# Feed-forward chunks on one core: the next chunk's rows turned a tile sooner, the first gate tile ahead of two down tiles, batch 0 of attention prepared three tiles sooner

## The edit

Rows of the next chunk get their statistics earlier (in most chunks during the chunk before), are normalized behind hidden tile 2, turned at tile 4 instead of 5, and split into `xh`, `xl` or, in every second chunk, into `xah`, `xal`, which lie in `qst`. At a chunk's start TensorE makes the first gate and up tile, then the last two down tiles of the chunk before (one before the change). In the last chunk down tile 2 moves behind the last gate tile. The steps that prepare batch 0 for attention are placed anew by the tables at the top. The last chunk is stored in two halves. The loops over chunks of the second feed-forward are written out. The split of the projection weights is spread over chunks 0 and 1. The chunk 1 rows of attention are normalized at (3, 5). The core of the diff:

```diff
 
-FIRST_X_AT = (2, 3)
-FIRST_PROJECT_AT = [(2, 4), (2, 5), (3, 1)]
-FIRST_V_AT = (3, 0)
-FIRST_HIGH_AT = [(3, 0), (3, 2)]
-FIRST_MIDDLE_AT = [(3, 1), (3, 3)]
-FIRST_KV_AT = [(2, 4), (2, 5), (2, 5), (3, 0), (3, 1)]
-FIRST_Q_AT = [(3, 1), (3, 1), (3, 1), (3, 2), (3, 3)]
-SECOND_NORMALIZE_AT = [(0, 0), (0, 1)]
+FIRST_X_AT = (2, 0)
+FIRST_PROJECT_AT = [(2, 1), (2, 2), (2, 3)]
+FIRST_V_AT = (3, 5)
+FIRST_HIGH_AT = [(2, 4), (3, 0)]
+FIRST_MIDDLE_AT = [(3, 0), (3, 2)]
+FIRST_KV_AT = [(2, 2), (2, 2), (2, 2), (2, 4), (3, 0)]
+FIRST_Q_AT = [(2, 5), (2, 5), (2, 5), (3, 1), (3, 2)]
+PROJECTIONS_ACT_AT = [(0, 3), (0, 4), (1, 1)]
+PROJECTIONS_POOL_AT = [(1, 1), (1, 2), (1, 5)]
...
@@ -410,11 +416,16 @@
                     write(b + 1, Q_TILE + 1)
             max_rows(B - 1, 3)
 
-            with sp.Fori(0, B) as c:
-
+            def store(first, count):
+                sp.dma_start(out_rows[:, first:first + count, :], X[:, first:first + count, :]).then_inc(stored, 16)
+
+            for c in range(B - 1):
                 sp.wait_ge(x_done, PRIMED + 2 * B * X_PER_CHUNK + X_PER_CHUNK * (c + 1))
-                sp.dma_start(out_rows[:, tiles(c, 0, NT), :], X[:, tiles(c, 0, NT), :]).then_inc(stored, 16)
-            sp.wait_ge(stored, 16 * B)
+                store(c * NT, NT)
+            for p in range(X_PER_CHUNK):
+                sp.wait_ge(x_done, PRIMED + (3 * B - 1) * X_PER_CHUNK + p + 1)
+                store((B - 1) * NT + 2 * p, 2)
+            sp.wait_ge(stored, 16 * (B + 1))
 
 
...
                         last = pe.transpose(tr_bank[k][:, P * t:P * t + P], src[:, t, P * k:P * k + P], ident[:, :])
                     last.then_inc(xT_ready, 1)
 
-            def hidden(acc, m, low, x=None):
+            def hidden(acc, n, m, low, x=None):
+                high_part, low_part = x_parts(n)
                 for k in range(KC):
                     if x is not None:
                         pe.wait_ge(xl_done, KC * x + k + 1)
                     cols = slice(P * m, P * m + P)
...
                     transpose_v(0, tr_bank[0])
                 if at == FIRST_PROJECT_AT[2]:
-                    project_qkv(0, 2, tr_bank[1])
+                    pe.wait_ge(raw_done[0], 1)
+                    project_qkv(0, 2, tr_bank[0])
 
             def chunk(stage, c, following, low, gated=0):
 
                 n = c + (B if stage else 0)
-                late = stage == 0 and c == B - 2
+                early = stage > 0 or c == 1
                 for i in range(HT):
                     if i >= gated:
                         gate_up(n, i, low, order(stage, c) if i == 0 else None)
-                    if i == 0 and not (isinstance(c, int) and c == 0):
-                        down(n - 1, HT - 1, low)
-                    if i == 2 and isinstance(n, int) and n == 0:
+                    if i == 0 and c > 0:
+                        for kt in range(HT - (1 if stage and c == 1 else 2), HT):
+                            down(n - 1, kt, low)
+                    if i == 2 and n == 0:
                         pe.wait_ge(wTl_done, len(GU_PARTS) + 3)
-                    if stage == 0 and (i < 3 or i == HT - 1):
+                    if stage == 0 and i < 3:
                         first_batch((c, i))
-                    if i == HT - 1 and following is not None and not late:
+                    if i == 4 and following is not None and early:
                         transpose_x(order(stage, c + 1))
-                    if i >= 2:
+                    if i == HT - 1 and following is None:
+                        down(n, 2, low)
+                    if i >= 2 and not (i == 4 and following is None):
                         down(n, i - 2, low, PRIMED + X_PER_CHUNK * (c + stage * B) if i == 2 else None)
-                    if stage == 0 and 3 <= i < HT - 1:
+                    if stage == 0 and i >= 3:
                         first_batch((c, i))
-                    if i == HT - 1 and late:
+                    if i == 4 and following is not None and not early:
                         transpose_x(order(stage, c + 1))
-                    if i == HT - 1:
-                        down(n, HT - 2, low)
+                if following is None:
+                    down(n, HT - 2, low)
 
             def find_low():
...
                     dve.wait_ge(rstd_done, n + 1)
-                    dve.wait_ge(xT_ready, KC * n)
+                    if to is xn:
+                        dve.wait_ge(xT_ready, KC * n)
                 dve.tensor_scalar(to[:, t, :], X[:, tiles(c, t, 1), :].rearrange("p a c -> p (a c)"),
                                   mean[:, t:t + 1], rstd[:, t:t + 1], ALU.subtract, ALU.mult).then_inc(xn_done, 1)
...
                         dve.tensor_tensor(part[:, 2, :], rot, part[:, 1, :], ALU.subtract).then_inc(ql_done[Q_TILE], 1)
 
                 def first_batch(c, i):
-                    if c == 1 and i in (2, 4):
-                        for t in (i - 2, i - 1):
-                            tile_stats(0, t)
-                    if (c, i) == (1, 4):
-                        aggregate(FIRST)
-                    if (c, i) == (2, 1):
+                    if (c, i) == (1, 1):
+                        dve.wait_ge(x_done, PRIMED + X_PER_CHUNK)
+                        row_stats(FIRST, 0)
+                    if (c, i) == (1, 3):
+                        row_sums(FIRST, 0)
+                    if (c, i) == (1, 5):
                         for t in range(NT):
                             normalize_tile(FIRST, 0, t, xa)
-                    if (c, i) == FIRST_X_AT:
-                        low_x(FIRST, xah, xal)
+                    if (c, i) == (2, 1):
+                        row_stats(order(0, B - 1), B - 1)
+                        row_sums(order(0, B - 1), B - 1)
                     for step, at in enumerate(FIRST_Q_AT):
                         if (c, i) == at:
                             first_q(step)
-                    if (c, i) == (3, 4):
+                    if (c, i) == (3, 3):
                         row_stats(B + 1, 1)
...
                 def chunk(c, following, first=False):
                     n = c + base
                     nx = None if following is None else order(stage, c + 1)
-                    before = not isinstance(c, int) or c > 0
-                    late = stage == 0 and c == B - 2
+                    ahead = (stage == 0 and c == 0) or (stage > 0 and c < B - 2)
                     hidden(n, 0)
-                    if before:
-                        for p in range(2):
-                            add_down(stage, c - 1, p)
+                    for p in range(2 if c > 0 else 0):
+                        add_down(stage, c - 1, p)
+                        if p == 0 and stage == 0 and (c, 0) == FIRST_X_AT:
+                            low_x(FIRST, xah, xal)
                     hidden(n, 1)
                     if first:
                         dve.wait_ge(low_read, 4)
                         dve.tensor_reduce(low_rows[:, :], low_parts[:, :], AX.X, ALU.max).then_inc(low_rows_done, 1)
                         find_low()
-                    if following is not None and not late:
                         row_stats(nx, following)
                         row_sums(nx, following)
                     if stage == 0:
                         first_batch(c, 1)
                     hidden(n, 2)
-                    if late:
-                        row_stats(nx, following)
-                        row_sums(nx, following)
+                    if following is not None and not first:
+                        normalize(nx, following)
                     if stage == 0:
                         first_batch(c, 2)
                     hidden(n, 3)
-                    if following is not None and not late:
+                    if first:
                         normalize(nx, following)
+                    elif ahead:
+                        row_stats(nx + 1, c + 2)
                     if stage == 0:
                         first_batch(c, 3)
                     hidden(n, 4)
-                    if late:
-                        normalize(nx, following)
+                    if following is not None:
+                        low_x(nx, *x_parts(n + 1))
+                    if first:
+                        row_stats(nx + 1, c + 2)
+                    elif ahead:
+                        row_sums(nx + 1, c + 2)
                     if stage == 0:
                         first_batch(c, 4)
                     hidden(n, 5)
-                    if following is not None:
-                        low_x(nx)
-                    if stage == 0 and c == 1:
-                        row_sums(FIRST, 0)
+                    if first:
+                        row_sums(nx + 1, c + 2)
                     if stage == 0:
                         first_batch(c, 5)
 
                 if stage == 0:
                     chunk(0, 1, first=True)
-                if stage:
-                    with dve.Fori(1, B - 1) as c:
```

(118 more changed lines are left out.)

6 lines of the change are left out of this document (3 added, 3 removed).

## The computation

```python
def _qlinear(x, wq, scale):
    W = (wq.astype(jnp.float32) - ZERO_POINT) * scale[:, None]
    return jnp.einsum('bsd,hd->bsh', x, W)
...
gate = jax.nn.silu(_qlinear(x, wq_gate, s_gate))       # 256 -> 704
return _qlinear(gate * _qlinear(x, wq_up, s_up), wq_down, s_down)
...
x = L0_attn_x
x = x + 0.5 * ffn(_layernorm(x))
x = x + attn(_layernorm(x), Wq, Wk, Wv, Wproj)
x = x + 0.5 * ffn(_layernorm(x))
```

## Baseline

| what | before |
|---|---|
| time, median of 3 runs | 403.85 us (401.44 to 404.28) |
| profiled execution, its own time | 406.99 us |
| its span | 405.2 us |
| TensorE busy | 350.5 us (87%) |
| VectorE busy | 277.6 us (69%) |
| GpSimd busy | 216.1 us (53%) |

### Its profile

One profiled execution on the slowest core, in us unless ns is written; L12 is line 12 of the kernel. 1 busy time (PEld: TensorE's weight loads), 2 busy tenths in 40 slices (PEclk: granted clock), 3 DMA queues, 4 the chain that ended last, 5 costly groups with the idle time before them and its releaser, 6 DMA issues.

```text
span 405.2 us, 6752 instructions
## 1 busy us (share of the span) xinstructions
PE 350.5 (87%) x2360; PEld 236.3 (58%) x2375; DVE 277.6 (69%) x570; ACT 214.0 (53%) x385; POOL 216.1 (53%) x252
## 2 busy tenths in 40 slices
PE   1787999999377777999889998999999999898991
PEld 1776878787244433554465544654464588676781
DVE  4864589868668775588767887788863355868632
ACT  2657244556212665676646776476656834343450
POOL 6128265568904689277792887822223333535451
PEclk9999899999769697999999999999999999999996
DMA  8900000013551435115342053411000000101011
GB/s 263 287 2 1 0 2 0 14 41 106 188 161 26 145 105 157 27 45 182 106 157 58 25 173 104 157 40 42 3 1 4 2 1 2 52 2 52 0 54 55
DMA packets 24307, 28.79 MB, mean 71 GB/s; under 512 B 5072, under 2 KB 20432, under 8 KB 24272
## 3 DMA queue, kind: packets, MB, share of 16 engines
q1 hardware_dynamic: 24272, 28.33, 23.2%
HBM read 13.44 MB, written 11.53 MB: 62 GB/s over the span
## 4 chain that ended last, share of the span: by engine, by line
PE 29%; POOL 20%; DVE 12%; issue 6%; ACT 6%; DMA 4%; SPq 3%; POOLq 0%; another core or an unknown queue 0%; DVEq 0%; ACTq 0%
PE bank L424 7%; PE bank L662 5%; POOL hl L1392 5%; PE bank L426 4%; DMA q_swap<-q_raw 4%; DVE mneg L975 4%; PE bank L647 3%; POOL parts L1374 3%; POOL q_swap L1376 3%; PE bank L428 3%; PE bank L618 3%; POOL xn L1355 3%; POOL q_swap L1379 3%; ACT pT L1235 3%; SPq L373 2%
## 5 line engine op out<-in xcount | busy, mean ns | idle before, releaser
L975 DVE TENSOR_REDUCE mneg<-bank 128x1 f32<-128x384 f32 (+3 forms) x176 | 106.7, 635 | 41.0 <-PE bank L623 38.1
L1235 ACT ACTIVATE pT<-bank 128x512 f32<-128x512 f32 x160 | 90.1, 594 | 43.0 <-PE bank L647 42.8
L1392 POOL TENSOR_TENSOR hl<-hf,hh 128x512 fp32r<-128x512 f32 (+1 forms) x48 | 64.7, 1350 | 76.0 <-ACT hh L1171 75.9
L618 PE MATMUL bank<-kst,qst 96*128 96x128 bf16 (+3 forms) x256 | 65.2, 313 | 11.1 <-DMA qst<-expand 7.1
L424 PE MATMUL bank<-xh,guh 128*128 128x512 f32 x176 | 71.6, 407 | 2.0 <-DVE hf L864 1.8
L1441 POOL TENSOR_SCALAR_AFFINE_SELECT pT<-pT 128x512 f32<-128x512 f32 x64 | 39.6, 635 | 56.0 <-ACT pT L1235 56.0
L426 PE MATMUL bank<-xl,guh 128*128 128x512 f32 x176 | 69.4, 394 | 0.0
L647 PE MATMUL bank<-qst,kst 99*128 99x512 bf16 (+3 forms) x256 | 62.0, 307 | 7.2 <-ACT pT L1235 3.6
L864 DVE SCALAR_TENSOR_TENSOR hf<-bank,s_gu,sg 128x512 f32<-128x512 f32 (+1 forms) x48 | 35.7, 746 | 37.4 <-ACT sg L1163 18.5
L424 PE MATMUL bank<-dh,hh 128*128 128x256 f32 (+1 forms) x192 | 51.5, 301 | 8.0 <-POOL hl L1392 7.7
L1171 ACT ACTIVATE hh<-hf 128x512 fp32r<-128x512 f32 (+1 forms) x48 | 30.1, 630 | 48.7 <-DVE hf L864 41.4
(11 more groups left out here) (140 smaller groups left out, 528.2 us busy)
## 6 DMA issues: line engine op xcount, KB each, us to landing
qst<-expand SPq DMA_DIRECT2D x16, 384.0 KB, 4.0
expand<-parts SPq DMA_DIRECT2D x12, 384.0 KB, 3.0
q_swap<-q_raw SPq DMA_DIRECT2D x24, 128.0 KB, 2.4
expand<-parts SPq DMA_DIRECT2D x12, 256.0 KB, 3.2
out_dram<-X SPq DMA_DIRECT2D x4, 512.0 KB, 3.2
X<-L_attn_x_dram SPq DMA_DIRECT2D x1, 1536.0 KB, 9.3
expand<-parts SPq DMA_DIRECT2D x12, 128.0 KB, 3.2
kst<-expand SPq DMA_DIRECT2D x4, 384.0 KB, 3.7
```

The costliest lines, as they stand in the source:

```text
L618: pe.matmul(acc[:, keys * a:keys * a + keys], qst[0:QROWS, 4 * g + h, P * j:P * j + P], kst[0:QROWS, b % 2, g, 0:keys], start=(a == 0), st ...
L975: dve.tensor_reduce(mneg[:, g % 2, heads[0]:heads[-1] + 1, j], acc[:, 0:keys * len(heads)].rearrange("p (a k) -> p a k", k=keys), AX.X, AL ...
L1235: act.activation(pT[:, g % 2, i, :], p_bank[w % P_BANKS][:, :], ACT.Exp, scale=float(HD) ** -0.5).then_inc(exp_done, 1)
L1392: pool.tensor_tensor(hl[0:rows, i, :], hf[0:rows, i % 2, :], hh[0:rows, i, :].bitcast(F32), ALU.subtract).then_inc(hl_done, 1)
```

## Expected

The prediction took TensorE's standing still as the bound: waits for the queries' read and GpSimd's low parts, and a falling clock. Gains of 6.5, 1, 3 and 1.5 us, less 0.3, gave 392 us, between 387 and 398.

## Measured

| what | before | changed |
|---|---|---|
| median of 22 runs | 405.43 us (401.44 to 408.88) | 401.81 us (399.39 to 408.30) |
| profiled execution, its own time | 406.99 us | 400.86 us |
| its span | 405.2 us | 399.0 us |

The account below looks back on a forecast made before the run.

Parts of the forecast that it names:

- the first feed-forward and its hand-over to attention: Up to the start of attention: 6.5 us from a sooner queries' read, say 1 us from the second rows' low part.
- The path of batch 0: Before attention: query parts written near 94.3 us, read near 100, first score near 105 to 106; first feed-forward ends near 101.
- What sets the start of attention: At the hand-over: a chain of DMAs, not work, bounds it; some 4 us of wait stays, 6.5 us are gained.
- The wait for the second rows' low part: At the start of attention: TensorE's 1.1 us wait goes, as those rows are normalized ahead; say 1 us gained.
- Attention: In its drain, ahead of the last heads: VectorE's added row statistics cost 0.3 us.
- The second feed-forward: There a gate tile ahead of two down tiles covers most of TensorE's 2.6 and 1.6 us waits: 3 us gained.
- The tail: At the end: cover for the last down tile from the one moved, and a halved last store: 1.5 us together.
- The other side: Busy VectorE takes statistics, low parts and query steps late, delaying every hidden tile: 409 us; slower by over 1%: 0.02.

## Review

### Why the prediction was wrong

It said faster, by 12 us, to 392 (387 to 398), with 0.92 on a gain of over 1%; measured were 401.8, 3.6 us less than before, or 0.8%. The direction held, the size was off by three times. The main cause: the first feed-forward and its hand-over to attention, which were to bring 7.5 us of the 12, brought nothing (batch 1's projection at 118.92 us, before at 118.98), because a step of GpSimd for batch 0, the rest of its key/value tile (2.37 us), was now placed ahead of the low part of hidden tile (2, 5). TensorE waited 2.64 us for that part until 88.00 us, and its granted clock then fell from 1.00 to 0.50, the lower of its two levels (1.2 instead of 2.4 GHz), for 3.4 us. In three other executions, of kernels with the same steps up to there, the wait was 2.50 to 2.56 us and the low clock lasted 6.8 us; in them the projection came at 120.9 to 121.4 us, so that there the two stages lost 2 us. With that single step moved behind the low part the wait was 1.07 us, the clock stayed at 1.00, the projection came at 117.25 us, and the ratio to the kernel before fell from 0.9923 (0.9899 to 0.9947) to 0.9812 (0.9756 to 0.9868), by about 4.5 us (2 to 7 by the two intervals). That is about half of what was missing. The other half is a gain that the hand-over did not have to give: even so the projection came only 1.7 us sooner than before, not 7.5; what the second feed-forward and the tail gained beyond their 4.5 us (6.9 in the changed kernel) made up 2.4 us of that. The Trainium skill, page "TensorE: Matmul & The Clock Gate", "Part 1: The HAM clock gate", names these two levels and has the clock fall when TensorE stands idle; the trace agrees on the levels, with 1.00 or 0.50 in each microsecond but those in which it switches, and the clock fell during the wait in three executions and 2.2 us after its end in the fourth.

Point by point:

- **The path of batch 0.** That its DMAs would be issued some 7 us sooner was right: the queries' read came at 100.11 us, against "near 100". That TensorE would reach the end of the first feed-forward near 101 was the step that failed, and it had no reason given: before, the last matmul ended at 106.9. The last down tile now started at 108.42 us, 3.4 us later than before, behind a 2.70 us wait for GpSimd. The forecast read GpSimd's queue for the steps of batch 0 only, where they got quicker, and not for the low parts that stand behind them.
- **What sets the start of attention.** The 5.3 us wait for the read before was taken as worth as much. Beside it ran a second path: the last down tile, VectorE's sum of it (106.89 to 111.19 us before), then the row maxima and the low part of batch 1's rows. Batch 1's projection, which depends on that path, started at 118.98 us before and at 118.92 after. With the preparation of batch 0 put back by a tile, its read was issued 7.2 us later, counted from the last hidden tile, and the ratio stayed at 0.9927: the read has time to spare. With GpSimd's step ahead of the last low part taken away, the last down tile came 1.3 us sooner behind its hidden tile and nothing was gained (0.9947, 0.9906 to 0.9987), since the normalization of batch 1's rows, 4.3 us beside three steps of GpSimd where before it took 1.45, now held VectorE until the sum. Counted from the last hidden tile the hand-over did gain, 15.06 us instead of 17.25, but the last hidden tile came 2.13 us later.
- **The wait for the second rows' low part,** said to go for 1 us. It stayed at 0.91, and was 0.91 to 0.99 in every altered kernel: the sum and the row maxima stand ahead of it on VectorE, and the rows were normalized ahead of the sum in all of them.
- **Attention** was charged 0.3 us for the row statistics in its drain. From batch 1's projection to tile (0, 1) of the second feed-forward it took 202.25 us, 0.8 more than before; over all profiled executions it took 201.0 to 202.3, with the statistics out of the drain 201.1, so the term is too small to be told.
- **The second feed-forward,** said to bring 3 us from the gate tile ahead of two down tiles. It brought 5.8 us. The waits for low parts, which that gate tile was to cover, fell only from 2.6 to 2.2 us between 300 us and the end; the 1.6 us for VectorE's hidden tile went. With only one down tile behind the gate tile the stretch was 0.7 us longer; with the row statistics (3.2 us of VectorE in each of two chunks) put back between hidden tiles 1 and 2 it was 3.4 us longer. The term was mis-sized and for the wrong reason: what had held TensorE there was mostly VectorE's queue. Of the 1.7 us left, 0.4 comes from the down tile moved in the last chunk (next point); the rest was not taken apart.
- **The tail,** said to bring 1.5 us. The down tile moved behind the last gate tile shifts the mark of the last hidden tile, so it is read from a place that both kernels share: from down tile 1 of the last chunk to the first sum of its rows the same matmuls took 9.21 us (383.53 to 392.74) instead of 9.58 (388.26 to 397.84). The move brought 0.4 us. From that sum to the end it took 6.3 us instead of 7.4: of these 1.1 us, 0.9 is the last DMA of the store, which took 3.0 us from issue to landing with 256 KB and 3.9 before with 512 KB. The split store was not tried by itself.
- **The other side.** The rival was that VectorE would bring hidden tiles late, to 409 us. In chunk 2 that happened: (2, 3) went from 74.93 to 78.57 us. But with the rotary steps left beside the normalization (5.35 us) and only the rest step moved, the time fell all the same; that delay did not reach the next chunk, whose tile (3, 0) came 23.6 us after (2, 0) with the slow normalization and with the quick one.

What stays open: why the low clock at 88 us lasted 3.4 us in one execution and 6.8 in three, behind nearly equal waits; and how much of the 4.5 us regained is the wait and how much the clock. An estimate from the traces: from tile (3, 0) to (3, 5) it took 15.05 us with the step moved, 17.12 with the short dip and 18.50 to 18.52 in two executions with the long one, while the waits differ by 1.4 to 1.6 us; so of that stretch some 1.5 us is the wait, and the dip costs 0.5 us when it is short and 2 us when it is long. With one down tile behind the gate tile TensorE waited 1.37 us for the low part of tile (2, 4) and 1.02 us for that of (2, 5), and the clock stayed at 1.00, with the last hidden tile at 103.69 us against 105.86 to 106.30 in the three with the long dip; but the median of that kernel (401.61 us) was as the change's. Its profiled execution, 399.77 us, was 1.8 us quicker than that median, so its other executions may well have had the dip.

### What to carry to other kernels

When steps of a side task are moved, list what stands behind each of them in its engine's queue. GpSimd was 54% busy and still held the part that TensorE wanted next, and that one step cost this kernel more than all moves of the first feed-forward brought. A wait that ends last is worth only the distance to the next path; look for what else the first consumer, here VectorE's sum and maxima, has to do before it. Work that one chunk needs from VectorE, such as row statistics, is best taken where no tile of TensorE's waits behind it.

### What was not expected of the hardware

VectorE's normalization of four tiles (one f32 input, 128x256 each) takes longer by the steps of GpSimd that run beside it, about 1.0 us for each step of 1.3 us:

| GpSimd steps beside it | normalization |
|---|---|
| none | 1.38 us |
| one | 2.34 to 2.37 us |
| two | 3.35 us |
| three | 4.29 to 4.36 us |
| four | 5.33 to 5.35 us |

One more, with two steps and most of a third beside it, took 3.82 us. Three from the timelines, the first two of the kernel before, the last of the changed kernel:

```profile
12.40 1.38 DVE L801 TENSOR_SCALAR xn<-X,mean,rstd 128x256 f32<-128x256 f32 x4 [0.16 <-POOL rstd L1347]
...
79.12 2.37 DVE L801 TENSOR_SCALAR xn<-X,mean,rstd 128x256 f32<-128x256 f32 x4 [1.43 <-POOL rstd L1347]
```

```profile
73.31 5.33 DVE L819 TENSOR_SCALAR xn<-X,mean,rstd 128x256 f32<-128x256 f32 x4 [0.98 <-POOL rstd L1369]
```

GpSimd loses too: its rest step took 1.16 us for the third tile of batch 0 and 2.37 us for the key/value tile, beside VectorE's query steps. The Trainium skill, page "SBUF — State Buffer", "SBUF: two separate sides", has a port pair that a GpSimd instruction shares with a VectorE instruction that has two SBUF inputs or runs in a two-port mode, and that the one which starts first holds for its whole length; the trace agrees in that each step of GpSimd adds most of its own length to the normalization.

At 88 us TensorE's clock fell in the four executions in which it waited 2.50 to 2.64 us at one place, and did not where it waited 1.07 us, or 0.81 and 0.50 us, or 1.37 and 1.02 us. Short waits did not keep it up everywhere: in the kernel before it fell from 1.00 to 0.50 at 119.0 us, behind waits of 0.58 and 1.11 us.
